# Attention over a paged cache: new values written in place by ScalarE and VectorE instead of copied between partitions by DMA

## The chip, the core and the metric

The kernel runs on one core of a Trainium2 chip. The metric is the device time of one execution in microseconds, median of 3 runs. A core has five engines with instruction streams of their own: TensorE (PE in the profile; its weight loads are PEld), VectorE (DVE), ScalarE (ACT), GpSimd (POOL) and SyncE (SP), which here only issues DMAs. They meet through semaphores. Each engine has a sequencer that works through the instruction stream: it computes register values, hands work to the engine's queue, and either waits for a semaphore itself or leaves the wait to the queued instruction.

## The reference

64 sequences of 32 tokens, width 512, go through four residual layers. Three are small conditional layers and FFNs; the fourth is attention followed by a low-rank FFN, and attention is where this change lies:

```python
q, k, v = x @ Wq.T, x @ Wk.T, x @ Wv.T          # 32 query heads, 8 key/value heads, 128 wide
q, k = rope(rmsnorm(q, q_norm_w), pos), rope(rmsnorm(k, k_norm_w), pos)
kc, vc = k_cache[block_table], v_cache[block_table]   # 16 pages of 32: 512 old positions
scores = q @ concat([kc, k]).T * SCALE           # 512 old + 32 new keys; old ones masked by length
o = softmax(scores) @ concat([vc, v])            # 512 old + 32 new values
y = o @ Wo.T
```

Each sequence thus attends to 512 cached positions and to its own 32 new tokens. The value product has four 128-row pieces of old values and one 32-row piece of new values.

## The kernel before, in words

Everything before attention takes about 555 us and is not touched. Attention (function `attention`, lines 806 to 1422) works in 64 rounds: 4 passes `hp`, each over 2 key/value heads, times 16 tiles `n` of 4 sequences (128 tokens). A round has 8 steps `j`: sequence `b = j // 2` and head `v = j % 2`; `m = 8 n + j` counts steps. The order of every engine's work is written out by hand in a function `step`, and semaphores count what is done.

In step `j`, TensorE does `weigh` of the step before (12 matmuls with old values, 3 with new ones), `score` of the step two ahead, `turn_probs` (transposes of its probabilities), `turn_keys` (transposes of the keys three ahead), and then a piece of other work: in steps 0, 1 and 2 a projection of the next tile (12 matmuls of 512 columns; key and value first, then the two halves of the queries), in step 3 the transposes of the new keys (line 1376), in 4 and 5 those of the queries, in 4 to 7 the output product of the tile before. ScalarE takes exponentials, the upper half of each probability (`prob_hi`; numbers are kept as a sum of two f16 halves), the evacuations of transposes (`pt_evac`, lines 1108 and 1109; `kt_evac`), and squares for the norm. VectorE takes the masked maxima (`scores`: the copy of line 1155, then 1156), the lower half of each probability (`prob_lo`, line 1170), and rotary products (`rope`). GpSimd gathers the cached pages (`gather`: 4 DMAs of 1 MB a round) and ends the rotation (`rotate`: lines 985 to 992).

New values arrive in PSUM bank `PB[0]` with sequence `b` on partitions 32 b to 32 b + 31. ScalarE writes their upper half into `VH` (line 1087), VectorE the lower half (line 1207), both 128x256, in step 1 for the next tile. SyncE then copies, for each of the 4 sequences, 32 partitions of `VH` to partitions 96 to 127 of `VN` (`copy_values`, line 895); partitions 0 to 95 of `VN` stay zero. That piece multiplies the last 128 columns of the probability row: 96 old columns, which meet zeros, and the 32 new ones. `VN` has one buffer per sequence, so a copy waits until the round before has used it (`pv_mm`). `weigh` waits for it on `vn_in[b]`.

SyncE's stream also holds the weight loads of the next pass (`load_w`: 2, 4 and 4 DMAs of 512 KB for key/value, query and output weights). At the end of a pass these stand between the copies: the output weights after `wo_mm`, and right behind them the four copies for the next tile.

Of the kernel before, what the change touches and what calls it, by code (L numbers as in the profile page):

```python
# [16 lines left out]
F16 = mybir.dt.float16  # L17
I32 = mybir.dt.int32
ALU = mybir.AluOpType
# [786 lines left out]
def attention(nc, a, dram, res, banks, halves, Y):  # L806
# [21 lines left out]
    with ExitStack() as ctx:  # L828
        def sb(name, shape, dt):
# [9 lines left out]
        PH = sb("PH", [P, 2, 2, CL + S], F16)  # L839
# [10 lines left out]
        VH = sb("VH", [P, 2, 2, 2 * HD], F16)  # L850
        VN = sb("VN", [P, BT, 2, 2 * HD], F16)
# [16 lines left out]
                 "kn_lo qt_hi qt_lo sn_ev mnew_ok y_add kv_in0 kv_in1 kv_in2 kv_in3 vn_in0 vn_in1 vn_in2 vn_in3 "  # L868
# [3 lines left out]
        vn_in = [s[f"vn_in{b}"] for b in range(BT)]  # L872
# [6 lines left out]
        with nc.Block() as block:  # L879
            @block.sync  # L880
            def _(sp):
# [5 lines left out]
                def new_values(n, b, first):  # L887

                    if b == 0:
                        sp.wait_ge(s["vh_lo"], n + 1)  # L890
                    if not first:
                        sp.wait_ge(s["pv_mm"], n * J - J + 2 * b + 2)
# [9 lines left out]
                sp.wait_ge(s["vn_zero"], 1)  # L902
                for b in range(BT):
                    new_values(0, b, True)
                    copy_values(0, b)
                new_values(1, 0, False)
                copy_values(1, 0)
                for b in range(1, BT):
                    new_values(1, b, False)
                    copy_values(1, b)  # L910

                def two(n):

                    for i in range(2):
                        for b in range(BT):
                            new_values(n + i, b, False)
                            copy_values(i, b)

                with sp.Fori(0, HP - 1) as hp:
                    with sp.Fori(1, NT // 2 - 1) as k:
                        two(hp * NT + 2 * k)
                    for b in range(BT):
                        new_values(hp * NT + (NT - 2), b, False)
                        copy_values(0, b)
                    sp.wait_ge(s["kv_mm"], hp * NT + NT)
                    load_w(hp + 1, WKV_RANGE, "wkv_in")
                    for b in range(BT):
                        if b == 1:  # L930
                            sp.wait_ge(s["q_mm"], hp * (2 * NT) + 2 * NT)
                            load_w(hp + 1, WQ_RANGE, "wq_in")
                        new_values(hp * NT + (NT - 1), b, False)
                        copy_values(1, b)
                    for b in range(BT):
                        new_values(hp * NT + NT, b, False)
                        copy_values(0, b)
                    sp.wait_ge(s["wo_mm"], hp * NT + NT)
                    load_w(hp + 1, WO_RANGE, "wo_in")
                    for b in range(BT):  # L940
                        new_values(hp * NT + (NT + 1), b, False)
                        copy_values(1, b)
                with sp.Fori(1, NT // 2) as k:
                    two(2 * k + (HP - 1) * NT)
                for b in range(BT):
                    sp.wait_ge(vn_in[b], 16 * NR)

            @block.gpsimd
            def _(pool):
# [45 lines left out]
                pool.memset(VN[:, :, :, :], 0.0).then_inc(s["vn_zero"], 1)  # L995
# [55 lines left out]
            def _(act):  # L1051
# [25 lines left out]
                def slot(n, j, nn):  # L1077

                    if j == 0:
                        squares(nn, 0)  # L1080
                        if not isinstance(nn, int):
                            for b in range(BT):
                                act.wait_ge(vn_in[b], nn * 16 - 16)
                        if isinstance(nn, int):
                            act.activation(VH[:, nn % 2, 0, :], PB[0][:, 2 * HD:], ACT.Copy, scale=1.0 / WS).then_inc(s["vh_hi"], 1)
                        else:
                            act.activation(VH[:, ds(nn % 2, 1), 0, :], PB[0][:, 2 * HD:].unsqueeze(1), ACT.Copy, scale=1.0 / WS).then_inc(s["vh_hi"], 1)
# [10 lines left out]
                def prob_hi(m, j):  # L1098
# [3 lines left out]
                    act.activation(PH[:, j % 2, 0, :], SS[:, j % 2, :], ACT.Copy, scale=st[:, j % 2, 4:5]).then_inc(s["ph_hi"], 1)  # L1102
# [42 lines left out]
            def _(dve):  # L1145
# [22 lines left out]
                def prob_lo(m, j):  # L1168
                    dve.wait_ge(s["ph_hi"], m + 1)
                    dve.scalar_tensor_tensor(PH[:, j % 2, 1, :], SS[:, j % 2, :], st[:, j % 2, 4:5], PH[:, j % 2, 0, :],  # L1170
# [29 lines left out]
                def slot(n, j, nn):  # L1200
                    if j == 0:
                        dve.wait_ge(s["vh_hi"], nn + 1)
                        if isinstance(nn, int):
                            dve.scalar_tensor_tensor(VH[:, nn % 2, 1, :], PB[0][:, 2 * HD:], 1.0 / WS, VH[:, nn % 2, 0, :],
                                                     ALU.mult, ALU.subtract).then_inc(s["vh_lo"], 1)
                        else:
# [78 lines left out]
            def _(pe):  # L1285
# [406 lines left out]
```

## Time and profile before

| | |
|---|---|
| median of 3 runs | 3044.91 us (3041.35 to 3046.58) |
| profiled execution | 3042.99 us, of which span 3041.2 us |
| mean granted TensorE clock | 0.966 of full speed |
| TensorE busy | 2732.7 us, 90% of the span |
| VectorE, ScalarE, GpSimd busy | 72%, 69%, 38% |
| copies `VN<-VH` | 256 DMAs of 32 KB, median 1.8 us from issue to landing, at most 9.1 |
| attention | from about 560 to 2970 us of the span |

The busy share of TensorE is near its limit in attention and does not say what a wait costs; for that one reads the rows in which TensorE sat idle, what ended each, and how long one round takes. A matmul's row shows its start and its latency: matmuls overlap, so the next one starts well before the row's duration is over.

### The profile page before, as it was taken

How to read it: one execution, taken by the hardware profiler on the slowest of the kernel's cores; microseconds unless marked ns; L12 is line 12 of the kernel's file. 1: busy time of each engine (PE TensorE's matmuls, PEld its weight loads, DVE VectorE, ACT ScalarE, POOL GpSimd, SP SyncE). 2: the span in 40 equal slices, each digit the busy share in tenths (PEclk: the TensorE clock that was granted, in tenths of full speed). 3: DMA queues.
4: the chain of work that ended last, by engine and by line, in shares of the span. 5: the costliest groups of instructions: out<-in, count | busy, mean ns of one | idle time of the engine just before them, and what ended most of it. 6: DMA issues, size and time to landing. Idle time of an engine off the chain costs nothing. (4 is left out here: it accounts for less than half of the span.)

```text
span 3041.2 us, 86515 instructions
## 1 busy us (share of the span) xinstructions
PE 2732.7 (90%) x27500; PEld 1822.3 (60%) x27500; DVE 2187.8 (72%) x6029; ACT 2085.4 (69%) x5577; POOL 1163.0 (38%) x1735
## 2 busy tenths in 40 slices
PE   1778778699999999899999998999999899999997
PEld 1344444366666666666666666666666666666663
DVE  5666666577777777677777776777777677777764
ACT  4545545377777777677777776777777677777772
POOL 4010110244444444344444444444444344444422
PEclk7899889799999999999999999999999999999999
DMA  4546545633333343333333433333334433333324
GB/s 176 187 144 212 169 156 170 226 116 114 114 119 122 117 161 119 130 126 114 119 123 114 155 122 131 116 114 126 116 114 155 141 114 114 121 121 120 121 86 135
DMA packets 116658, 408.20 MB, mean 134 GB/s; under 512 B 16338, under 2 KB 41234, under 8 KB 83090
## 3 DMA queue, kind: packets, MB, share of 16 engines
q0 software_dynamic: 38720, 273.17, 26.4%
q1 hardware_dynamic: 77906, 134.63, 13.4%
q8 instruction: 16, 0.26, 0.0%
q14 instruction: 16, 0.13, 0.0%
HBM read 352.17 MB, written 47.19 MB: 131 GB/s over the span
## 5 line engine op out<-in xcount | busy, mean ns | idle before, releaser
L1102 ACT ACTIVATE PH<-SS,st 128x544 f16<-128x544 f32 x512 | 382.6, 747 | 153.3 <-DVE st L1166 153.2
L1155 DVE COPY SS<-SN 128x32 f32<-128x32 f32 x512 | 183.9, 359 | 404.2 <-PE bank L100 383.2
L98 PE MATMUL bank<-PT,KV 128*128 128x128 f16 x2048 | 373.5, 221 | 82.9 <-ACT PT L1109 60.8
L1170 DVE SCALAR_TENSOR_TENSOR PH<-SS,st,PH 128x544 f16<-128x544 f32 x512 | 440.9, 861 | 1.2 <-ACT PH L1102 1.2
L1060 ACT ACTIVATE SS<-SS,st 128x544 f32<-128x544 f32 x512 | 390.1, 762 | 0.0
L1156 DVE CUSTOM_DVE_ANT_0 SS<-bank,MK,mnew 128x512 f32<-128x512 f32 x512 | 380.4, 743 | 0.0
L1316 PEld LDWEIGHTS bank<-ident,PH 128*128 128x128 f16 x4096 | 286.1, 98 | 147.4 <-issue 54.6
L1108 ACT ACTIVATE PT<-bank 128x512 f32<-128x512 f32 x512 | 302.9, 592 | 103.9 <-PE bank L1317 103.8
L99 PE MATMUL bank<-PT,KV 128*128 128x128 f16 x2048 | 371.5, 220 | 0.0
L100 PE MATMUL bank<-PT,KV 128*128 128x128 f16 x2048 | 371.5, 220 | 0.0
L1316 PE MATMUL bank<-ident,PH 128*128 128x128 f16 x4096 | 342.4, 220 | 6.4 <-DVE PH L1170 1.3
L1074 ACT ACTIVATE junk<-bank 128x128 f32<-128x128 f32 x640 | 177.3, 277 | 237.6 <-PE bank L100 221.9
L1295 PE MATMUL bank<-ident,KV 128*128 128x128 f16 x4096 | 315.2, 220 | 0.7 <-ACT KT L1056 0.7
L1056 ACT ACTIVATE KT<-bank 128x512 f32<-128x512 f32 x512 | 310.0, 606 | 6.7 <-PE bank L1295 6.4
L966 POOL DMA_INDIRECT KV<-kv_split,ic x256 | 266.5, 1041 | 112.5 <-issue 111.5
L965 POOL TENSOR_TENSOR mark<-power 128x1 f32<-128x1 f32 x256 | 74.7, 292 | 605.6 <-PE bank L100 595.4
L98 PE MATMUL bank<-W,x3T 128*128 128x512 f16 x768 | 294.2, 383 | 13.1 <-DMA W<-w_split 13.1
L99 PE MATMUL bank<-W,x3T 128*128 128x512 f16 x768 | 293.8, 383 | 0.0
L100 PE MATMUL bank<-W,x3T 128*128 128x512 f16 x768 | 293.6, 382 | 0.0
L98 PEld LDWEIGHTS bank<-PT,KV 128*128 128x128 f16 x2048 | 200.6, 98 | 146.9 <-ACT PT L1109 88.4
L1295 PEld LDWEIGHTS bank<-ident,KV 128*128 128x128 f16 x4096 | 252.8, 99 | 1.5 <-ACT KT L1056 1.0
L985 POOL TENSOR_TENSOR TK<-TK,T 128x256 f32<-128x256 f32 x64 | 46.4, 725 | 515.8 <-DVE T L1198 515.8
(279 smaller groups left out, 7631.5 us busy)
## 6 DMA issues: line engine op xcount, KB each, us to landing
bg_raw<-in_bulk SPq DMA_DIRECT2D x75, 512.0 KB, 4.2
w_split<-bg_split SPq DMA_DIRECT2D x80, 256.0 KB
W<-w_split SPq DMA_DIRECT2D x40, 512.0 KB, 5.5
kv_split<-bg_split SPq DMA_DIRECT2D x128, 128.0 KB
VN<-VH SPq DMA_DIRECT2D x256, 32.0 KB, 1.8
YT<-in_x SPq DMA_DIRECT2D x5, 1024.0 KB, 6.4
x_rows<-X SPq DMA_DIRECT2D x4, 1024.0 KB, 4.3
KV<-kv_split,ic POOLq DMA_INDIRECT x256, 5.8
```

The source lines that it names most:

```text
L98: pe.matmul(psum, left(0), right(0), start=first, stop=False, skip_group_check=True)
L99: pe.matmul(psum, left(0), right(1), start=False, stop=False, skip_group_check=True)
L100: return pe.matmul(psum, left(1), right(0), start=False, stop=last, skip_group_check=True)
L966: pool.indirect_dma_start(KV[:, b, :, :].rearrange("p c n -> p (c n)"), None, kv_rows, bass.IndirectOffsetOnAxis(ic[:, b:b + 1], 0)).then_ ...
L1056: act.activation(KT[:, j % 2, :, :].rearrange("p h k -> p (h k)").bitcast(F32), KTB[:, :], ACT.Copy).then_inc(s["kt_ev"], 1)
L1060: act.activation(SS[:, j % 2, :], SS[:, j % 2, :], ACT.Exp, bias=st[:, j % 2, 1:2], scale=SC, accum_out=st[:, j % 2, 2:3]).then_inc(s["exp ...
L1102: act.activation(PH[:, j % 2, 0, :], SS[:, j % 2, :], ACT.Copy, scale=st[:, j % 2, 4:5]).then_inc(s["ph_hi"], 1)
L1108: act.activation(PT[:, j % 2, :, 0:CL].bitcast(F32), PTB[:, :].rearrange("p (h k) -> p h k", h=2), ACT.Copy).then_inc(s["pt_ev"], 1)
L1156: dve.tensor_tensor_reduce(SS[:, j % 2, 0:CL], SB[j % 2][:, :], MK[:, j // 2, :], 1.0, mnew[:, j:j + 1], ALU.add, ALU.max, st[:, j % 2, 0: ...
L1170: dve.scalar_tensor_tensor(PH[:, j % 2, 1, :], SS[:, j % 2, :], st[:, j % 2, 4:5], PH[:, j % 2, 0, :], ALU.mult, ALU.subtract).then_inc(s[ ...
L1295: last = pe.transpose(halves[2][:, (h * CC + c) * P:(h * CC + c + 1) * P], KV[:, b, c, k0:k0 + HD], res["ident"][:, :])
L1316: pe.transpose(halves[3][:, (h * CC + c) * P:(h * CC + c + 1) * P], PH[:, j % 2, h, c * P:(c + 1) * P], res["ident"][:, :])
```

## The change

`VN` gets two buffers and is written directly. For sequence `b`, ScalarE and VectorE write the 32 partitions that hold it, at 32 b, into buffer `n % 2`; the other 96 partitions of that operand were zeroed once and are never written. So one instruction over 128 partitions becomes four over 32, on both engines. `VH`, the copies, and the four semaphores `vn_in` are gone; SyncE's stream keeps the weight loads alone. `weigh` now waits for `vh_lo` at a value computed from `n`, and addresses `VN` through a register. The probability row is 640 columns instead of 544, zero beyond the 32 new ones, and the last transpose takes the 128 columns from 512 - 32 b on, so that the new columns land on the partitions where that sequence's values stand. GpSimd zeroes 4096 columns of `VN` instead of 2048, and 4 x 96 of `PH`.

```diff
-        PH = sb("PH", [P, 2, 2, CL + S], F16)
+        PH = sb("PH", [P, 2, 2, CL + P], F16)
-        VH = sb("VH", [P, 2, 2, 2 * HD], F16)
-        VN = sb("VN", [P, BT, 2, 2 * HD], F16)
+        VN = sb("VN", [P, 2, BT, 2, 2 * HD], F16)
...
-                def copy_values(slot, b):
-                    sp.dma_start(VN[P - S:P, b, :, :], VH[S * b:S * b + S, slot, :, :]).then_inc(vn_in[b], 16)
...
                 with sp.Fori(0, HP - 1) as hp:
...
                     sp.wait_ge(s["wo_mm"], hp * NT + NT)
                     load_w(hp + 1, WO_RANGE, "wo_in")
-                    for b in range(BT):
-                        new_values(hp * NT + (NT + 1), b, False)
-                        copy_values(1, b)
...
-                pool.memset(VN[:, :, :, :], 0.0).then_inc(s["vn_zero"], 1)
+                pool.memset(VN[:, :, :, :, :], 0.0).then_inc(s["vn_zero"], 1)
+                pool.memset(PH[:, :, :, CL + S:], 0.0).then_inc(s["vn_zero"], 1)
...
                         if not isinstance(nn, int):
-                            for b in range(BT):
-                                act.wait_ge(vn_in[b], nn * 16 - 16)
...
-                            act.activation(VH[:, ds(nn % 2, 1), 0, :], PB[0][:, 2 * HD:].unsqueeze(1), ACT.Copy, scale=1.0 / WS).then_inc(s["vh_hi"], 1)
+                            act.wait_ge(s["pv_mm"], nn * J - J)
+                        for b in range(BT):
+                            q = slice(S * b, S * b + S)
+                            act.activation(VN[q, ds(nn % 2, 1), b, 0, :], PB[0][q, 2 * HD:].unsqueeze(1), ACT.Copy,
+                                           scale=1.0 / WS).then_inc(s["vh_hi"], 1)
...
-                            dve.scalar_tensor_tensor(VH[:, ds(nn % 2, 1), 1, :], PB[0][:, 2 * HD:].unsqueeze(1), 1.0 / WS,
-                                                     VH[:, ds(nn % 2, 1), 0, :], ALU.mult, ALU.subtract).then_inc(s["vh_lo"], 1)
+                        for b in range(BT):
+                            q = slice(S * b, S * b + S)
+                            dve.wait_ge(s["vh_hi"], nn * BT + b + 1)
+                            dve.scalar_tensor_tensor(VN[q, ds(nn % 2, 1), b, 1, :], PB[0][q, 2 * HD:].unsqueeze(1), 1.0 / WS,
+                                                     VN[q, ds(nn % 2, 1), b, 0, :], ALU.mult, ALU.subtract).then_inc(s["vh_lo"], 1)
...
-                        last = pe.transpose(halves[4 + j % 2][:, h * P:(h + 1) * P], PH[:, j % 2, h, CL + S - P:CL + S], res["ident"][:, :])
+                        last = pe.transpose(halves[4 + j % 2][:, h * P:(h + 1) * P], PH[:, j % 2, h, CL - S * b:CL - S * b + P], res["ident"][:, :])
...
-                        pe.wait_ge(vn_in[b], n * 16 + 16)
+                        pe.wait_ge(s["vh_lo"], n * BT + b + 1)
...
-                    mm3(pe, o, lambda h: VN[:, b, h, v * HD:(v + 1) * HD],
+                    mm3(pe, o, lambda h: VN[:, ds(n % 2, 1), b, h, v * HD:(v + 1) * HD].rearrange("p o d -> p (o d)"),
```

TensorE's stream in step 7 before, from the end of `turn_keys` to the next `score` (`weigh` of step 6; `a_` names are semaphores, REGISTER_ALU and ISA are the sequencer's own instructions):

```order
L1322 REGISTER_ALU
L98 MATMUL bank4<-PT,KV 128x128 [waits a_vn_in3,a_pt_ev]
...
L98 MATMUL bank4<-PT,VN 128x128
L99 MATMUL bank4<-PT,VN 128x128
L100 MATMUL bank4<-PT,VN 128x128
L1300 REGISTER_ALU
L98 MATMUL bank1<-KT,QT 128x512 [waits a_ttr,a_qt_lo,a_kt_ev]
```

The same place in the changed kernel:

```order
L1276 REGISTER_ALU
L1278 REGISTER_ALU [waits a_pt_ev]
L98 MATMUL bank4<-PT,KV 128x128 [waits a_vh_lo]
...
L98 ISA
L98 MATMUL bank4<-PT,VN 128x128
L99 MATMUL bank4<-PT,VN 128x128
L100 ISA
L100 MATMUL bank4<-PT,VN 128x128
L1253 REGISTER_ALU
L98 MATMUL bank1<-KT,QT 128x512 [waits a_ttr,a_qt_lo,a_kt_ev]
```

Two register instructions stand in front of the products with new values in each step, 16 a round. In steps 3, 5 and 7 the wait for `pt_ev` has moved from the first matmul to a register instruction of the sequencer, because the count of `vh_lo` has to be computed first.

VectorE's stream in step 1 before, from the lower half of the probabilities to the rotation of the new keys:

```order
L1170 SCALAR_TENSOR_TENSOR PH<-SS,st,PH 128x544 [waits a_ph_hi]
L1266 TENSOR_SCALAR MK<-iota2,lcol 128x512 [waits a_lc_ok]
L1207 ISA [waits a_vh_hi]
L1207 REGISTER_ALU
L1207 SCALAR_TENSOR_TENSOR VH<-bank6,VH 128x256
L1190 ISA
```

And in the changed kernel, up to the second of four:

```order
L1125 SCALAR_TENSOR_TENSOR PH<-SS,st,PH 128x544 [waits a_ph_hi]
L1219 TENSOR_SCALAR MK<-iota2,lcol 128x512 [waits a_lc_ok]
L1159 REGISTER_ALU
L1160 ISA [waits a_vh_hi]
L1160 REGISTER_ALU
L1160 SCALAR_TENSOR_TENSOR VN<-bank6,VN 32x256
L1159 REGISTER_ALU
L1160 ISA [waits a_vh_hi]
L1160 SCALAR_TENSOR_TENSOR VN<-bank6,VN 32x256
```

One evacuation became four, each with its own wait; what follows (the rotation, then the sums and the next step's copy) keeps its order. ScalarE's stream at its place in step 1 changes in the same way.

## Rows read from the trace of the kernel before

**Rows 1.** Waits, 700 to 2900 us (who waited for what: us, times, longest).
```profile
PE bank L98 <- ACT PT L1109: 52.9, 119, 0.5
PE bank L98 <- DMA VN<-VH: 22.1, 3, 7.9
PE bank L98 <- issue: 12.6, 59, 0.3
```
**Rows 2.** Timeline, SP's queue and PE at 1224 us (start, us, what [idle before]).
```profile
1223.97 2.89 SPq L884 DMA_DIRECT2D W<-w_split  x4
1227.08 44.13 SPq L895 DMA_DIRECT2D VN<-VH  x8
...
1235.83 0.29 PE L98 MATMUL bank<-PT,KV 128*128 128x128 f16 x1 [6.96 <-DMA VN<-VH]
```
**Rows 3.** Stretch after it: PE, PEld, DVE, ACT, POOL busy, clock, DMA.
```profile
1235.83:1240.60 4.77, 4.77 (x36) 3.94 (x37) 1.52 (x6) 1.52 (x4) 0.00 (x0) 0.50 0.00 0
```
**Rows 4.** Timeline, PE: line 1376, once a round, in four rounds.
```profile
1204.89 0.39 PE L1376 MATMUL bank<-identf,TK 128*128 128x128 f32 x2
...
1250.93 0.39 PE L1376 MATMUL bank<-identf,TK 128*128 128x128 f32 x2
...
1506.20 0.39 PE L1376 MATMUL bank<-identf,TK 128*128 128x128 f32 x2
...
1542.67 0.39 PE L1376 MATMUL bank<-identf,TK 128*128 128x128 f32 x2
```
**Rows 5.** Timeline, ACT in steps 1 and 2 of a round.
```profile
1531.16 0.38 ACT L1087 ACTIVATE VH<-bank 128x256 f32 x1
1531.44 0.27 ACT L1116 ACTIVATE OT<-bank 128x128 f32 x1
...
1535.45 0.28 ACT L1074 ACTIVATE junk<-bank 128x128 f32<-128x128 f32 x1 [1.21 <-PE bank L100]
```
**Rows 6.** Timeline, DVE in steps 1 and 2 of the same round.
```profile
1534.02 0.42 DVE L1207 SCALAR_TENSOR_TENSOR VH<-bank,VH 128x256 f32 x1
1534.36 0.41 DVE L1196 TENSOR_TENSOR TK<-bank,tab 128x256 f32<-128x256 f32 x1
...
1536.79 0.18 DVE L1155 COPY SS<-SN 128x32 f32<-128x32 f32 x1 [1.36 <-PE bank L100]
```
**Rows 7.** Timeline, POOL and DVE in steps 1 to 5 of the round before.
```profile
1498.87 0.72 POOL L985 TENSOR_TENSOR TK<-TK,T 128x256 f32<-128x256 f32 x1 [7.52 <-DVE T L1198]
...
1506.47 1.04 POOL L992 TENSOR_TENSOR TQ<-TQ,rstd 128x512 f32<-128x512 f32 x1
...
1510.01 1.28 POOL L985 TENSOR_TENSOR TQ<-TQ,T 128x512 f32<-128x512 f32 x1
...
1506.64 1.46 DVE L1170 SCALAR_TENSOR_TENSOR PH<-SS,st,PH 128x544 f16<-128x544 f32 x1
...
1509.98 1.36 DVE L1155 COPY SS<-SN 128x32 f32<-128x32 f32 x1
...
1512.40 0.77 DVE L1170 SCALAR_TENSOR_TENSOR PH<-SS,st,PH 128x544 f16<-128x544 f32 x1
```
**Rows 8.** Timeline, PE in steps 5 to 7, and ACT in step 7.
```profile
1513.42 0.38 PE L1316 MATMUL bank<-ident,PH 128*128 128x128 f16 x4
...
1516.37 0.38 PE L98 MATMUL bank<-W,OT 128*128 128x512 f16 x1
...
1520.50 0.23 PE L98 MATMUL bank<-PT,KV 128*128 128x128 f16 x1 [0.41 <-ACT PT L1109]
...
1520.17 0.27 ACT L1109 ACTIVATE PT<-bank 128x128 f32<-128x128 f32 x1
```
**Rows 9.** Instructions of line 98: the sequencer's (ns min/median/max, first and last start).
```profile
L98 PEldq FUSED_REGOPS  x760: 46/46/113, 69.9 to 2932.3; - x190
```
**Rows 10.** Timeline, PE before the first round.
```profile
576.50 0.61 PE L98 MATMUL bank<-W,x3T 128*128 128x512 f16 x1 [4.46 <-DMA W<-w_split]
```
**Rows 11.** Line 966, the gather issued at 1225.6 us.
```profile
DMA to landing us min/median/max: 8.7/8.7/8.7
```

More of the change, by code:

```diff
@@ L871, in attention @@
         kv_in = [s[f"kv_in{b}"] for b in range(BT)]
-        vn_in = [s[f"vn_in{b}"] for b in range(BT)]
         KTB, PTB, PB = banks[2], banks[3], [banks[6], banks[7]]
@@ L901, in _ @@
                 load_w(0, WO_RANGE, "wo_in")
-                sp.wait_ge(s["vn_zero"], 1)
-                for b in range(BT):
[L904 to L909, printed above, removed]
-                    copy_values(1, b)
-                def two(n):
-                    for i in range(2):
-                        for b in range(BT):
-                            new_values(n + i, b, False)
-                            copy_values(i, b)
-                with sp.Fori(0, HP - 1) as hp:
[L922 to L926, printed above, removed]
+                with sp.Fori(0, HP - 1) as hp:
                     sp.wait_ge(s["kv_mm"], hp * NT + NT)
                     load_w(hp + 1, WKV_RANGE, "wkv_in")
[L929 to L937, printed above, removed]
+                    sp.wait_ge(s["q_mm"], hp * (2 * NT) + 2 * NT)
+                    load_w(hp + 1, WQ_RANGE, "wq_in")
                     sp.wait_ge(s["wo_mm"], hp * NT + NT)
                     load_w(hp + 1, WO_RANGE, "wo_in")
-                    for b in range(BT):
-                        new_values(hp * NT + (NT + 1), b, False)
[L942 to L946, printed above, removed]
+                for name, pieces in (("wkv_in", WKV_RANGE), ("wq_in", WQ_RANGE), ("wo_in", WO_RANGE)):
+                    sp.wait_ge(s[name], HP * len(pieces) * 16)
             @block.gpsimd
@@ L1077, in slot @@
                 def slot(n, j, nn):
+                    first = isinstance(nn, int) and nn == 0
                     if j == 0:
                         squares(nn, 0)
+                        if first:
+                            act.wait_ge(s["vn_zero"], 2)
                         if not isinstance(nn, int):
-                            for b in range(BT):
-                                act.wait_ge(vn_in[b], nn * 16 - 16)
-                        if isinstance(nn, int):
-                            act.activation(VH[:, nn % 2, 0, :], PB[0][:, 2 * HD:], ACT.Copy, scale=1.0 / WS).then_inc(s["vh_hi"], 1)
-                        else:
-                            act.activation(VH[:, ds(nn % 2, 1), 0, :], PB[0][:, 2 * HD:].unsqueeze(1), ACT.Copy, scale=1.0 / WS).then_inc(s["vh_hi"], 1)
+                            act.wait_ge(s["pv_mm"], nn * J - J)
[3 more added lines that the diff above has]
+                                           scale=1.0 / WS).then_inc(s["vh_hi"], 1)
                     if j in (1, 2):
@@ L1308, in turn_probs @@
                 def turn_probs(m, j):
+                    b = j // 2
                     pe.wait_ge(s["prob"], m + 1)
```

18 lines of the change are left out of this document (4 added, 14 removed).

## The prediction

> **What bounds the kernel now.** I read the waits of the whole stretch between 700 and 2900 us first, then the timeline at the longest of them, then the length of single rounds, and last the timelines of the other engines in a round without a long wait.
>
> The waits show TensorE as the bound: it sits idle for little else than three causes [rows 1]. ScalarE's evacuation of the transposed probabilities is late 119 times, by under 0.5 us; something on its own sequencer ends a wait of 0.2 us once a round; and three times it waits for a copy `VN<-VH`, 22.1 us together. The timeline shows why there are three: after the last tile of a pass SP issues four weight loads of 512 KB and then the copies of the next tile, so these stand in the queue behind 2 MB, and the product with new values starts 6.96 us late [rows 2]. That wait has an aftermath. The granted clock over the following 4.8 us is 0.50 [rows 3], the 1.2 GHz level, which TensorE had fallen to while it stood still; work of 2.4 us at full speed takes 4.8.
>
> The length of a round checks this from outside. Line 1376 comes once a round, so two starts give its length: 1542.67 - 1506.20 = 36.47 us without such a wait, 1250.93 - 1204.89 = 46.04 with it [rows 4]. The excess is 9.57 us: 6.96 of waiting and 2.61 of slow clock and restart.
>
> **The change part by part.** The sum is made against the profiled execution, 3042.99 us.
>
> *Copies and their wait.* Nothing in the new stream puts new values behind weights, so the three waits go: 22.1 + 3 x 2.61 = 29.9 us. What is late next at that place? The load of the output weights is issued where it was, after `wo_mm`, and is wanted in step 4, some 15 us after its start. The gather issued at 1225.6 us lands 8.7 us later, at 1234.3 [rows 11]; its keys are wanted just before line 1376, which without the excess comes at 1250.93 - 9.57 = 1241.4. Both have about 7 us to spare, so I take the whole 29.9. Bounds: 29.9, and 9 if each of the three found another wait of 7 us.
>
> *Four evacuations for one.* ScalarE's 128x256 evacuation holds the engine 1531.44 - 1531.16 = 0.28 us, VectorE's 1534.36 - 1534.02 = 0.34 [rows 5, 6]. The columns stay 256, so I price each 32-row one the same: 3 x 0.28 = 0.84 more on ScalarE and 3 x 0.34 = 1.02 on VectorE a round; upper end 0.1 us more for each, for register work. (Lower end zero, if fewer rows are cheaper.) ScalarE then waits 1.21 us for TensorE's projection [rows 5], which covers 0.84. VectorE's next wait is 1.36 [rows 6]; it loses 1.02, and 0.18 more because the upper half of the probabilities comes 0.84 later than now, when it came just early enough. 1.20 against 1.36 is covered, barely. TensorE asks for the result of that step only after the next transposes of keys, where it has over a us left. So at first hand: nothing. Without cover this would be 0.84 to 1.2 us in each of 62 rounds, 52 to 74 us.
>
> *What the shift does on VectorE and GpSimd.* This is the part that no row gives directly. Line 1170 of VectorE takes 0.77 us when alone and 1.46 when GpSimd's line 992 is running; the copy of line 1155, 0.18 alone [rows 6], takes 1.36 while GpSimd's 985 runs [rows 7]: one stands until the other is done. The Trainium skill (SBUF — State Buffer, Who interferes with whom) states this as a lock: GpSimd's port pair is VectorE's second, a VectorE instruction with two SBUF inputs is blocked for the whole of a GpSimd one that reads SBUF, and the first to issue wins. These rows agree with it, and by that rule a shift of 1.2 us changes who wins, in either direction; that is weighed as rivals below. I walk it through with the durations of rows 7. GpSimd's rotation of the new keys starts 1.20 later and now lies over VectorE's copy in step 2, which costs VectorE 0.4 to 0.8 there, inside a cover of the same kind. The next rotation (985, then 992) starts 0.9 to 1.4 later: 985 now covers the copy in step 3 (0.4 to 0.9 lost), but 992 comes after line 1170 instead of across it (0.69 won). Net at the end of step 3: 0.3 earlier to 0.2 later. TensorE waits there 12.6 / 59 = 0.2 us a round [rows 1]. In step 4 the copy of 1.36 is free, and the lower half of the probabilities, for which TensorE stands 1513.42 - (1512.40 + 0.77) = 0.25 us in step 5 [rows 7, 8], comes up to that much earlier or not at all, by who gets the port. From -0.3 to +0.2 and from -0.25 to 0 I take a third of what could be won, -0.08 a round: 62 x -0.08 = -5 us. Bounds for both places: -0.55 to +0.35 with a chain I have not seen.
>
> *Register work on TensorE.* A register instruction of its sequencer takes 46 ns [rows 9]; 16 more a round are 0.74 us, 46 us over 62 rounds if all of it shows. I take nothing: where one already stands in front of a matmul right behind 15 short ones, in step 6, that matmul shows no idle time [rows 8], so the sequencer is ahead of the engine there.
>
> *The wait that moved.* In step 7 TensorE waits for ScalarE's last evacuation: it ends at 1520.17 + 0.27 = 1520.44, and the first product starts at 1520.50 [rows 8], 0.06 later, as the wait sits in the queued matmul and all behind it is queued too. In the changed stream the sequencer itself waits there. How long it takes from a semaphore that the sequencer waits for shows in step 5: line 1170 is done at 1513.17 and the transposes start at 1513.42, 0.25 later [rows 7, 8], with two sequencer instructions in between. So the price lies between 0 and 0.19; with one instruction in place of two I take 0.15, 62 x 0.15 = +9.3 us. The same move in steps 3 and 5 finds the evacuation done by then. Behind the waiting instruction stand 15 products and the next score; nobody else waits for them but what waits now.
>
> *The rest.* The larger zeroing delays GpSimd by some 0.5 us before the first round, and the four evacuations lie on the way to the first rotation; TensorE waits 4.46 us for weights there [rows 10], which hides both. SyncE's stream and the DMA queues lose 256 small transfers that nobody else waited for: nothing.
>
> Sum: 3042.99 - 29.9 - 5 + 9.3 = 3017.4 us for the profiled execution. The median of the runs stands 1.9 above it, so the forecast is **3019 us**.
>
> **The rivals.**
> 1. *The port decides against the kernel.* Place: step 2 to 5 on VectorE. For it: 1.20 us of delay against a cover of 1.36, and two collisions that arise. Against it: two that go. (By the rule of the Trainium skill cited above, either is as likely.) With +0.35 a round in place of -0.08: 3019 + 62 x 0.43 = 3046.
> 2. *The port decides for it.* Both waits of TensorE (0.3 and 0.25) go: 3019 - 62 x 0.47 = 2990. For it: these waits hang on exactly the blocked instructions. Against it: new ties in step 4.
> 3. *Slower: register work shows on TensorE.* Place: ahead of the new-value products in every step; price up to 0.74 us a round, so 3019 + 46 = 3065. It decides from 29.9 / 62 = 0.48 us a round on. For it: where the sequencer has just been released by a wait it starts with no lead, as in step 7. Against it: the row in step 6, and that products take longer each than their dispatch.
> 4. *The wait is replaced.* Gather or output weights come late at the three places, 7 us each with slow clock: 3019 + 3 x 9 = 3046. Against it: the spare 7 us above.
>
> That the change does not do what it says is no rival: no copy is left to wait for.
>
> **How the numbers follow.** Forecast 0.68, with its own range 3006 to 3032 (the moved wait from 0 to 0.19, the port from -0.25 to +0.15 a round); rival 1 0.08, rival 2 0.12, rival 3 0.06, rival 4 0.06. The range for 8 in 10 reaches down half way to rival 2 and up almost to rivals 1 and 4: 2998 to 3042. What a measurement of this kernel can tell from no change is about 0.2%, 6 us. Faster by more: the forecast, rival 2, and the milder part of 1 and 4, 0.83; no change: the rest of 1 and 4, 0.11; slower: rival 3, 0.06.
>
> **What the changed profile would show.** Right: no wait of TensorE of several us after 700, a clock of 1.00 throughout, all rounds within a few tenths of each other, some 36.4 to 36.7 us long. The moved wait shows as a gap of about 0.2 between ScalarE's evacuation and the first product of step 7. The walk shows in lines 1155 and 1170: the long ones should be in steps 2 and 3 instead of 3 and 4. ScalarE's and VectorE's idle time before step 2 should shrink to 0.4 and 0.2 and stay above zero. Wrong: rounds of 37 us and more, with idle time of TensorE put down to its sequencer (rival 3) or to VectorE (rival 1), or a wait for a DMA at the three ends of a pass (rival 4).

## The result and the profile after

The changed kernel takes **3100.22 us** (median of 6 runs, 3093.75 to 3102.48) against 3043.68 for the kernel before (6 runs, 3039.45 to 3046.69): ratio 1.0183, 95% interval 1.0170 to 1.0196. It is 57 us slower; the forecast was 3019, range 2998 to 3042.

In the waits between 700 and 2900 us, the copy that ended three waits of TensorE [rows 1] is gone, as is the short wait put down to its sequencer. Two new causes stand in their place, both VectorE's:

```profile
PE bank L1270 <- DVE PH L1125: 67.8, 115, 0.6
PE bank L98 <- ACT PT L1064: 56.0, 116, 0.5
PE bank L98 <- DVE KN L1167: 18.7, 58, 0.3
```

Line 1270 is the transposition of the probabilities (1316 before), line 1125 the lower half of the probabilities (1170 before). 115 waits in 58 rounds are two a round. Per round TensorE now waits (67.8 + 56.0 + 18.7) / 58 = 2.46 us; before, without the copies, it was (52.9 + 12.6) / 59 = 1.11 [rows 1].

The length of a round says the same from outside. The timeline of TensorE, line 1330 (1376 before), once a round, and under it the window of the whole stretch (busy time of PE, PEld, DVE, ACT and POOL, then granted clock, DMA share, GB/s):

```profile
1342.14 0.39 PE L1330 MATMUL bank<-identf,TK 128*128 128x128 f32 x2
...
1380.05 0.39 PE L1330 MATMUL bank<-identf,TK 128*128 128x128 f32 x2
```

```profile
700.00:2900.00 2200.00, 2055.64 (x22158) 1419.33 (x22156) 1832.19 (x5106) 1690.28 (x4817) 990.48 (x1452) 1.00 0.34 118
```

A round is 37.91 us here (37.90 in the median of all) where an ordinary one was 36.47 [rows 4], and none is 46 any more; the clock of the stretch is 1.00. So the expected 30 us came, and 1.43 us more in each of 62 rounds, 89 us, went: 3043.7 - 30 + 89 = 3103, against 3100 measured.

Where the 1.43 begins is seen in step 1. ScalarE and then VectorE, timelines of the changed kernel:

```profile
1368.43 1.56 ACT L1041 ACTIVATE VN<-bank 32x256 f32 x4
1370.02 0.28 ACT L1071 ACTIVATE OT<-bank 128x128 f32 x1
```

```profile
1369.08 0.18 DVE L1110 COPY SS<-SN 128x32 f32<-128x32 f32 x1 [2.08 <-PE bank L100]
...
1370.59 0.29 DVE L1130 SCALAR_TENSOR_TENSOR OT<-bank,OT 128x128 f32 x1 [0.48 <-ACT OT L1071]
...
1371.67 0.35 DVE L1219 TENSOR_SCALAR MK<-iota,lcol 128x512 bf16<-128x512 f16 x1
1371.93 1.77 DVE L1160 SCALAR_TENSOR_TENSOR VN<-bank,VN 32x256 f32 x4
1373.73 0.42 DVE L1151 TENSOR_TENSOR TK<-bank,tab 128x256 f32<-128x256 f32 x1
...
1374.90 0.58 DVE L1110 COPY SS<-SN 128x32 f32<-128x32 f32 x1
...
1376.54 1.21 DVE L1125 SCALAR_TENSOR_TENSOR PH<-SS,st,PH 128x544 f16<-128x544 f32 x1
...
1379.27 1.82 DVE L1110 COPY SS<-SN 128x32 f32<-128x32 f32 x1
```

ScalarE's four evacuations hold it 1370.02 - 1368.43 = 1.59 us, not 4 x 0.28 = 1.12; VectorE's hold it 1373.73 - 1371.93 = 1.80, not 1.36. VectorE also waits 0.48 for ScalarE. From the copy of step 1 to the rotation of the new keys it needs 1373.73 - 1369.08 = 4.65 us; in the kernel before 1534.36 - 1531.71 = 2.65, from the row below to the rotation in [rows 6]:

```profile
1531.71 0.18 DVE L1155 COPY SS<-SN 128x32 f32<-128x32 f32 x1 [2.08 <-PE bank L100]
```

That is 2.00 late, and the copy of step 2, which had waited 1.36 for TensorE [rows 6], follows without a wait. GpSimd meanwhile:

```profile
1374.72 0.73 POOL L937 TENSOR_TENSOR TK<-TK,T 128x256 f32<-128x256 f32 x1 [9.53 <-DVE T L1153]
...
1376.56 0.61 POOL L944 TENSOR_TENSOR TK<-TK,rstd 128x256 f32<-128x256 f32 x1
...
1378.64 1.09 POOL L918 DMA_INDIRECT KV<-kv_split,ic  x1 [0.49 <-issue]
1379.77 1.28 POOL L937 TENSOR_TENSOR TQ<-TQ,T 128x512 f32<-128x512 f32 x1
...
1385.24 1.29 POOL L937 TENSOR_TENSOR TQ<-TQ,T 128x512 f32<-128x512 f32 x1
```

Each long row of VectorE lies over one of these: 0.58 over the addition of the keys, 1.21 over their multiplication, 1.82 over the gather and the next addition, and it ends (1381.09) with that addition (1381.05). In step 4 the copy is held once more, until the addition of 1385.24 is done:

```profile
1384.81 1.76 DVE L1110 COPY SS<-SN 128x32 f32<-128x32 f32 x1
```

This is so in nearly every round. Over 700 to 2900 us the mean copy (second number behind the bar, ns) takes 663 in the changed kernel and 364 in the one before:

```profile
L1110 DVE COPY SS<-SN 128x32 f32<-128x32 f32 x464 | 307.6, 663 | 180.0 <-PE bank L100 155.1 <-DVE mnew L1179 17.3
```

```profile
L1155 DVE COPY SS<-SN 128x32 f32<-128x32 f32 x475 | 172.9, 364 | 374.0 <-PE bank L100 354.2 <-DVE mnew L1226 17.9
```

With 8 copies a round that is 2.4 us more; the lower halves of the probabilities (833 ns in place of 862) give back 0.2. VectorE is late from step 2 on, and in steps 4 and 5 TensorE stands for the probabilities, in step 4 also for the keys:

```profile
1383.17 0.38 PE L1270 MATMUL bank<-ident,PH 128*128 128x128 f16 x4 [0.60 <-DVE PH L1125]
...
1384.66 0.39 PE L98 MATMUL bank<-W,OT 128*128 128x512 f16 x1 [0.32 <-DVE KN L1167]
```

Theory 1: the four evacuations for one delay VectorE by more than its cover, and GpSimd's rotations then lie on its copies. Theory 2: register work and the moved wait on TensorE. The experiments take the parts away one by one.

### The profile page after: what moved, and what is told of

It is laid out like the page before. It is cut to its first block and busy times, and to the rows that moved or that the text cites. A ratio compares the mean times of both kernels' runs of the same rounds, so it can differ in the third digit from the quotient of the medians.

```text
span 3099.5 us, 87889 instructions
## 1 busy us (share of the span) xinstructions
PE 2732.4 (88%) x27500; PEld 1816.2 (59%) x27500; DVE 2413.9 (78%) x6221; ACT 2175.2 (70%) x5769; POOL 1190.7 (38%) x1736
## 5 line engine op out<-in xcount | busy, mean ns | idle before, releaser
L1110 DVE COPY SS<-SN 128x32 f32<-128x32 f32 x512 | 334.8, 654 | 202.2 <-PE bank L100 175.5
L1125 DVE SCALAR_TENSOR_TENSOR PH<-SS,st,PH 128x544 f16<-128x544 f32 x512 | 425.7, 831 | 6.8 <-ACT PH L1057 1.7
L917 POOL TENSOR_TENSOR mark<-power 128x1 f32<-128x1 f32 x256 | 48.5, 189 | 562.0 <-PE bank L100 551.6
```

The lines of the kernel that those rows point to most:

```text
L1110: dve.tensor_copy(SS[:, j % 2, CL:CL + S], SN[:, j, :]).then_inc(s["sn_cp"], 1)
L1125: dve.scalar_tensor_tensor(PH[:, j % 2, 1, 0:CL + S], SS[:, j % 2, :], st[:, j % 2, 4:5], PH[:, j % 2, 0, 0:CL + S], ALU.mult, ALU.subtrac ...
```

## The experiments

**The copies alone.** The kernel before, with four copies moved ahead of a load:

```diff
+                    for b in range(BT):
+                        new_values(hp * NT + (NT + 1), b, False)
+                        copy_values(1, b)
                     sp.wait_ge(s["wo_mm"], hp * NT + NT)
                     load_w(hp + 1, WO_RANGE, "wo_in")
-                    for b in range(BT):
-                        new_values(hp * NT + (NT + 1), b, False)
-                        copy_values(1, b)
```

> The kernel before with one move in SyncE's stream: at the end of a pass the four copies of the next tile but one are issued ahead of the load of the output weights instead of behind it. Nothing on the other engines changes. The theory that the three waits for a copy cost what the rows say (3 x 9.97 us of excess length of a round) expects no wait of several us after 700 us, rounds of 36.4 to 36.5 us throughout and a time of 3044 - 30 = 3014 us, 3010 to 3018. The rival, that the output weights or something else then come late at the same places, expects rounds of 40 us and more to remain there and 3030 to 3044 us.

Measured: 3012.51 us, ratio 0.9904 (0.9887 to 0.9920), rounds of 36.47. Waits of TensorE:

```profile
PE bank L98 <- ACT PT L1109: 53.9, 121, 0.5
PE bank L98 <- issue: 12.7, 59, 0.3
```

The three waits were worth 30.9 us, where the prediction had 29.9. Three moved lines have all of the change's gain.

**One evacuation in place of four.** The changed kernel, on each engine:

```diff
-                        for b in range(BT):
-                            q = slice(S * b, S * b + S)
-                            act.activation(VN[q, ds(nn % 2, 1), b, 0, :], PB[0][q, 2 * HD:].unsqueeze(1), ACT.Copy,
-                                           scale=1.0 / WS).then_inc(s["vh_hi"], 1)
+                        act.activation(VN[:, ds(nn % 2, 1), 0, 0, :], PB[0][:, 2 * HD:].unsqueeze(1), ACT.Copy,
+                                       scale=1.0 / WS).then_inc(s["vh_hi"], 1)
...
-                        pe.wait_ge(s["vh_lo"], n * BT + b + 1)
+                        pe.wait_ge(s["vh_lo"], n + 1)
...
```

> The changed kernel with a single 128x256 evacuation on ScalarE and a single one on VectorE in the place of four 32x256 each, all into the operand of the first sequence, so that the product with new values is taken with wrong or zero values. Everything else of the change stays, TensorE's register work and its moved wait too. Theory 1 (the four evacuations for one delay VectorE past its cover and push GpSimd's rotations onto VectorE's copies) expects rounds to fall from 37.90 to 36.3 to 36.7 us and a time of 3010 to 3025 us. Theory 2 (register work or the moved wait on TensorE) expects rounds of 37.9 us and 3095 to 3103 us.

Measured: 3007.28 us, 3 below the range expected, ratio 0.9876 (0.9859 to 0.9892), rounds of 36.47. The register work that picks the operand is still in it, and the round is to 0.01 us that of the kernel with moved copies, which has none.

The moved wait, however, is not in it, other than was expected. The count of `vh_lo` is n + 1 here and needs no computing at that place, so in step 7 the first product waits for `pt_ev` itself again. It starts (TensorE, then ScalarE) 1362.70 - (1362.38 + 0.27) = 0.05 us after the evacuation, as it did in the kernel before (0.06, rows 8):

```profile
1362.70 0.23 PE L98 MATMUL bank<-PT,KV 128*128 128x128 f16 x1 [0.41 <-ACT PT L1062]
```

```profile
1362.38 0.27 ACT L1062 ACTIVATE PT<-bank 128x128 f32<-128x128 f32 x1
```

In the changed kernel, where a register instruction of the sequencer waits, it is 1395.80 - (1395.40 + 0.27) = 0.13, and TensorE's idle time there is 0.48 in place of 0.41:

```profile
1395.80 0.23 PE L98 MATMUL bank<-PT,KV 128*128 128x128 f16 x1 [0.48 <-ACT PT L1064]
```

```profile
1395.40 0.27 ACT L1064 ACTIVATE PT<-bank 128x128 f32<-128x128 f32 x1
```

So the moved wait costs 0.07 us a round, 4 us in all, of the 1.43; what this run takes away is the four evacuations and this.

**Register work.** A fixed operand for TensorE (`lambda h: res["ident"][:, :]` in place of the register's choice), and in another kernel fixed addresses for all eight evacuations (`VS[q, 0, :]`, `VS[q, 1, :]`):

> The changed kernel in which TensorE's product with new values reads a fixed 128x128 operand (the identity) instead of the one that a register picks, so its sequencer has no register work there; the product's value is wrong. Theory 1 (the four evacuations) expects rounds of 37.8 to 37.9 us and 3092 to 3103 us. Theory 2 (register work on TensorE, 16 x 46 ns a round) expects rounds to fall by up to 0.74 us, to 37.2 us, and 3050 to 3060 us.

> The changed kernel in which the four evacuations of ScalarE and the four of VectorE go into a small fixed buffer, so that no register picks their address; the product with new values reads zeros. Their number and their 32x256 shape stay. In the changed kernel they follow each other 0.43 us (ScalarE) and 0.45 us (VectorE) apart where 0.28 and 0.34 was priced. If the register work makes the difference, the spacing falls to 0.28 and 0.34, VectorE's delay from about 2.0 to 1.2 us, and the round to 36.5 to 37.2 us, 3012 to 3057 us. If the number alone matters, the spacing stays above 0.4 and the round stays at 37.7 to 37.9 us, 3088 to 3103 us.

Measured: 3101.36 us (ratio 1.0188, 1.0171 to 1.0205) and 3099.83 us (1.0181, 1.0164 to 1.0198), rounds of 37.89 and 37.90. Neither register work costs anything that can be told from the spread. In the second kernel the evacuations still take 1.55 and 1.77 us for four, so registers are not what spaces them.

**Which engine's four?**

> The changed kernel with ScalarE's four evacuations as they are and a single 128x256 one on VectorE, so the lower half of the new values is left out for three of four sequences. In the changed kernel ScalarE's four take 1.59 us where one takes 0.28, and VectorE's evacuation of the output then waits 0.48 us for ScalarE. Theory 1, read as a delay of VectorE against its cover of 1.36 us: VectorE is late by some 0.5 us, which is covered, so rounds of 36.4 to 36.8 us and 3008 to 3030 us. If it is ScalarE's delay that costs the time (1.31 us against its cover of 1.21), rounds of 37.5 us and more and 3070 to 3100 us.

> The changed kernel with VectorE's four evacuations as they are and a single 128x256 one on ScalarE; the new values of three of four sequences are wrong. VectorE's four take 1.80 us where one takes 0.34, 1.46 more, against a cover of 1.36; nothing delays its evacuation of the output. Theory 1 as a threshold: rounds of 36.5 to 37.1 us and 3010 to 3050 us, between the kernel with one evacuation each (3007 us) and the changed one. If VectorE's four alone cost all of it: 37.7 to 37.9 us and 3085 to 3100 us. If ScalarE's do: 36.4 us and 3005 to 3012 us.

Measured: ScalarE's four alone 3007.97 us (ratio 0.9876, 0.9852 to 0.9901), rounds of 36.47: no loss. VectorE's alone 3068.22 us (1.0072, 1.0054 to 1.0089), rounds of 37.38, above the 36.5 to 37.1 expected. The second keeps the moved wait and its 0.07, the first does not. Without it, apart they cost 0 and 0.84 us a round, together 1.36: not a sum of parts but something that begins at a threshold.

**GpSimd's long instructions cut short.** Both kernels with:

```diff
-pool.tensor_tensor(t, t, t2, ALU.add).then_inc(s["turned"], 1)
+pool.tensor_tensor(t[:, 0:1], t[:, 0:1], t2[:, 0:1], ALU.add).then_inc(s["turned"], 1)
...
-pool.tensor_tensor(th, th, rstd[:, h0:h0 + nh].unsqueeze(2).to_broadcast([P, nh, HD]), ALU.mult).then_inc(s["roped"], 1)
+pool.tensor_tensor(t[:, 0:1], t[:, 0:1], rstd[:, h0:h0 + 1], ALU.mult).then_inc(s["roped"], 1)
...
```

> The changed kernel in which GpSimd's two long instructions of a rotation (the addition and the multiplication by the normaliser) work on one column instead of 256 or 512, so queries and keys are not rotated or normalised; constants are scaled down to keep the values small. VectorE's copies then never run beside a long GpSimd instruction of a rotation; the gathers' own work stays. If the collisions make the loss, rounds fall to 36.2 to 36.7 us and 3000 to 3025 us, no longer than in the kernel before with the same edit but for its three waits. If VectorE's direct lateness in step 2 (2.0 us against a cover of 1.36, 0.66 uncovered) makes it, the round stays some 0.6 us longer than in the kernel before with the same edit: 37.0 to 37.4 us, 3045 to 3070 us.

> The kernel before with the same edit of GpSimd's rotation (its two long instructions on one column, constants scaled down, so queries and keys are not rotated). It is the base for the changed kernel with that edit. Both theories expect ordinary rounds of 36.0 to 36.5 us, three rounds 9 to 10 us longer, and 3020 to 3045 us.

Measured: changed 2964.81 us (ratio to the unedited kernel before 0.9736, 0.9719 to 0.9752), rounds of 35.88; before 2991.98 us (0.9828, 0.9812 to 0.9845), ordinary rounds of 35.81. Both came out lower than expected: GpSimd's long instructions cost the kernel before 0.66 us a round too. With this edit the change gains 27 us, nearly all of the three waits. VectorE's timeline in the changed kernel with the edit:

```profile
1354.09 0.18 DVE L1110 COPY SS<-SN 128x32 f32<-128x32 f32 x1 [2.08 <-PE bank L100]
...
1358.72 0.42 DVE L1151 TENSOR_TENSOR TK<-bank,tab 128x256 f32<-128x256 f32 x1
...
1359.89 0.20 DVE L1110 COPY SS<-SN 128x32 f32<-128x32 f32 x1
```

It is as late as ever, 1358.72 - 1354.09 = 4.63 us, and the copy of step 2 has no cover either. But it takes 0.20, and the round is 0.07 us above its base in place of 1.43; the moved wait, which this kernel has and its base has not, accounts for that 0.07. Lateness is the trigger; what makes it a loss is GpSimd's long instructions.

The edit also lets GpSimd deliver its own results earlier, which could have been the gain instead. The waits speak against that: between 700 and 2900 us of the changed kernel VectorE never waits for GpSimd, and TensorE once, for 1.7 us.

**Why does a 32-row evacuation cost more than one of 128 rows?** Four of 128 rows (`VN[:, ds(nn % 2, 1), b, 0, :]`), then four on the first and four on the second 32 rows (`q = slice(0, S)`, `q = slice(S, 2 * S)`):

> The changed kernel with four evacuations a round on each engine, but each of all 128 rows instead of its sequence's 32, so the operands hold other sequences' values beside their own. It asks what sets the price of one: with 32 rows they follow each other 0.40 us (ScalarE) and 0.45 us (VectorE) apart, where a single one of 128 rows held its engine 0.28 and 0.34. If the few rows make them dearer, the spacing falls to 0.28 and 0.34 and the round to 36.5 to 37.2 us, 3010 to 3055 us. If a following operation of the same kind cannot begin before the one ahead has ended (0.38 and 0.42 us of duration), the spacing stays at 0.40 and 0.45, the round at 37.9 us and the time at 3095 to 3103 us.

> The changed kernel with all four evacuations of each engine on rows 0 to 31, so the new values of three of four sequences are left out. If the number of rows sets the price, the four follow each other 0.40 us (ScalarE) and 0.45 us (VectorE) apart as in the changed kernel, with rounds of 37.9 us and 3095 to 3103 us. If it is a start at another row than 0, or the change of it from one instruction to the next, they follow 0.28 and 0.34 us apart as with 128 rows, with rounds of 36.9 us and 3035 to 3045 us.

> The changed kernel with all four evacuations of each engine on rows 32 to 63, so the new values of three of four sequences are left out. If any start at another row than 0 sets the price, the spacing is 0.40 and 0.45 us and the round 37.9 us or more. If it is the change from one instruction to the next, the spacing within the four is 0.28 and 0.34 us, with a longer step only before the first and behind the last of them, rounds of 36.9 to 37.3 us and 3035 to 3065 us.

Measured: 3041.19 us (ratio 0.9992, 0.9983 to 1.0001), 3039.57 (0.9983, 0.9974 to 0.9992) and 3072.20 (1.0089, 1.0074 to 1.0104); rounds of 36.92, 36.88 and 37.42; the last is above the 36.9 to 37.3 us and 3035 to 3065 us expected. (In these three VectorE waits for the last of ScalarE's four each time. In the changed kernel ScalarE is done at 1370.02, ahead of VectorE's first at 1371.93, so that does not set the price.) ScalarE, then VectorE, with all four on the first 32 rows:

```profile
1377.57 1.15 ACT L1041 ACTIVATE VN<-bank 32x256 f32 x4
1378.63 0.25 ACT L1071 ACTIVATE OT<-bank 128x128 f32 x1
```

```profile
1380.54 1.40 DVE L1160 SCALAR_TENSOR_TENSOR VN<-bank,VN 32x256 f32 x4
1381.87 0.40 DVE L1151 TENSOR_TENSOR TK<-bank,tab 128x256 f32<-128x256 f32 x1
```

1.06 and 1.33 us for four; four of 128 rows take 1.05 and 1.33, so a quarter of the rows costs no less. VectorE with all four on the second 32 rows:

```profile
1399.59 0.35 DVE L1219 TENSOR_SCALAR MK<-iota,lcol 128x512 bf16<-128x512 f16 x1
1399.97 1.42 DVE L1160 SCALAR_TENSOR_TENSOR VN<-bank,VN 32x256 f32 x4
1401.42 0.42 DVE L1151 TENSOR_TENSOR TK<-bank,tab 128x256 f32<-128x256 f32 x1
```

Ahead of the four, 0.38 us pass from the start of the mask's instruction to the first of them, where the changed kernel, whose first one begins at row 0, shows 0.26 (1371.67 to 1371.93); behind them the four take 1.45 in place of 1.33. So 0.12 us is paid where the first row changes from one instruction to the next, on the way there and on the way back, and nothing within the four. In the changed kernel it changes four times a round on each engine: 1.59 - 1.06 = 0.53 us on ScalarE, 1.80 - 1.33 = 0.47 on VectorE.

The rounds can now be set against VectorE's time from the copy of step 1 to the key rotation, each the difference of two starts in its timeline:

| kernel | copy to rotation, us | round, us | moved wait in it |
|---|---|---|---|
| one evacuation each | 2.65 | 36.47 | no |
| four on ScalarE alone | 3.18 | 36.47 | no |
| four each, first 32 rows | 3.65 | 36.88 | yes |
| four on VectorE alone | 4.11 | 37.38 | yes |
| four each, second 32 rows | 4.16 | 37.42 | yes |
| changed kernel | 4.65 | 37.90 | yes |
| changed, GpSimd's instructions short | 4.63 | 35.88 (base 35.81) | yes (base no) |

From 3.65 on each microsecond of delay is one of the round (1.02 for 1.00). With the moved wait a round without loss is 36.47 + 0.07 = 36.54; drawn back, the line meets it at 3.32. So by this estimate the round had 0.67 us of slack (0.53 of it is shown: four on ScalarE alone lose nothing), not the 1.36 that VectorE waits in step 2. It is GpSimd's long instructions that make it so small, since with these cut short 1.98 us of delay costs nothing beyond the moved wait.

**The zeros on the other side.** New values are evacuated once per engine, and the transposed probabilities are written into an operand that is zero outside the sequence's rows:

```diff
-                    act.activation(PT[:, j % 2, :, CL:CL + P].bitcast(F32), OB[j % 2][:, 0:P].rearrange("p (h k) -> p h k", h=2),
+                    q = slice(S * (j // 2), S * (j // 2) + S)
+                    act.activation(PTN[q, j % 2, j // 2, :, :].bitcast(F32), OB[j % 2][q, 0:P].rearrange("p (h k) -> p h k", h=2),
...
-                    mm3(pe, o, lambda h: VN[:, ds(n % 2, 1), b, h, v * HD:(v + 1) * HD].rearrange("p o d -> p (o d)"),
-                        lambda h: PT[:, j % 2, h, CL:CL + P], False, True).then_inc(s["pv_mm"], 1)
+                    mm3(pe, o, lambda h: VH[:, ds(n % 2, 1), h, v * HD:(v + 1) * HD].rearrange("p o d -> p (o d)"),
+                        lambda h: PTN[:, v, b, h, :], False, True).then_inc(s["pv_mm"], 1)
```

> A third arrangement: new values are evacuated once per engine (128x256) into an operand without padding, two in turn, and the zeros stand on the probabilities' side: ScalarE's evacuation of the transposed new-value columns writes only the 32 rows of its sequence into an operand that is zero elsewhere. There are no copies, four evacuations become one, and the wait for new values ahead of the products is gone. Theory 1 (four evacuations make the loss, the wait and the register work on TensorE nothing) expects rounds of 36.47 us and 3005 to 3014 us. If the wait that moved to TensorE's sequencer cost what was predicted, 0.15 us a round, this kernel would be some 9 us faster than the one with one evacuation that keeps it (3007 us): 2998 us. If ScalarE's narrow evacuation costs more than the full one, rounds of 36.7 us and more.

Measured: 3038.34 us (ratio 0.9983, 0.9974 to 0.9992), rounds of 36.84, so the third case, and neither 36.47 nor 2998 us. (The 2998 could not come: the kernel with one evacuation, from which it was reckoned, does not keep the moved wait.) ScalarE's timeline where the sequence is not the first:

```profile
1370.52 0.60 ACT L1062 ACTIVATE PT<-bank 128x512 f32<-128x512 f32 x1 [1.20 <-PE bank L1269]
1371.14 0.27 ACT L1064 ACTIVATE PTN<-bank 32x128 f32<-32x128 f32 x1
1371.44 0.60 ACT L1010 ACTIVATE KT<-bank 128x512 f32<-128x512 f32 x1
```

0.62 and 0.30 us from start to start. Where it is the first, on row 0:

```profile
1378.23 0.60 ACT L1062 ACTIVATE PT<-bank 128x512 f32<-128x512 f32 x1 [0.21 <-PE bank L1269]
1378.73 0.25 ACT L1064 ACTIVATE PTN<-bank 32x128 f32<-32x128 f32 x1
1378.88 0.57 ACT L1010 ACTIVATE KT<-bank 128x512 f32<-128x512 f32 x1
```

0.50 and 0.15. It is the same change of the first row, paid twice in six of eight steps and on the path to TensorE.

**VectorE's copy to ScalarE.** The 128x32 copy of a step's new scores is done by ScalarE ahead of a wait:

```diff
-                    dve.tensor_copy(SS[:, j % 2, CL:CL + S], SN[:, j, :]).then_inc(s["sn_cp"], 1)
+                    act.activation(SS[:, j % 2, CL:CL + S], SN[:, j, :], ACT.Copy).then_inc(s["sn_cp"], 1)
```

> The changed kernel, with the copy of a step's new scores (128x32) moved from VectorE to ScalarE, where it stands ahead of a wait for VectorE; VectorE runs a 128x1 multiplication in its place, which only carries the wait. The four evacuations stay. In the changed kernel this copy stands 0.4 to 1.6 us behind GpSimd's gather and rotation in three steps. If these collisions turn the lateness into the loss, rounds fall from 37.90 to 36.5 us or below and the time to 3015 us or below. If VectorE's lateness itself is the loss, rounds stay above 37.3 us, 3065 us and more. The 128x1 multiplication may be held up in the place of the copy: then 37.9 us and 3100 us.

> The arrangement with the zeros on the probabilities' side, with the copy of a step's new scores moved from VectorE to ScalarE as well. The kernel before with GpSimd's rotations cut short had rounds of 35.81 us against 36.47, so 0.66 us a round is the most that the collisions cost there. Theory 1 expects rounds of 35.8 to 36.4 us and 2967 to 3005 us. If ScalarE's eight more copies a round (some 0.15 us each) lie on the chain from scores to probabilities, rounds of 36.5 us and more.

> The kernel before with two remedies: the copies of the next tile but one ahead of the output weights, and the 128x32 copy of a step's new scores on ScalarE instead of VectorE, with a 128x1 multiplication on VectorE that carries the wait. In the arrangement with the zeros on the probabilities' side the second remedy took the round from 36.84 to 36.39 us. If VectorE's copy is what GpSimd holds up here too, rounds of 35.9 to 36.3 us and 2975 to 3002 us. If ScalarE's eight copies fall on the chain to TensorE, or nothing is to be had because TensorE's own work fills 36.47 us, rounds of 36.4 to 36.8 us and 3010 to 3035 us.

Measured, in this order: 3061.20 us (ratio 1.0064, 1.0048 to 1.0079), rounds of 37.23; 3013.11 (0.9904, 0.9889 to 0.9919), 36.39; 2998.04 (0.9848, 0.9835 to 0.9861), 36.17. In the changed kernel it wins back 0.67 of the 1.43 us, less than expected; the second kernel's time is above the 2967 to 3005 us expected. In the changed kernel the lower half of the probabilities now takes the collisions, 1030 ns on average (columns: busy, mean ns, idle ahead) where it had 833, and TensorE waits for GpSimd's queries as well:

```profile
L1139 DVE SCALAR_TENSOR_TENSOR PH<-SS,st,PH 128x544 f16<-128x544 f32 x473 | 487.4, 1030 | 11.7 <-ACT PH L1065 11.7
```

```profile
PE bank L1355 <- POOL TQ L945: 28.6, 59, 3.3
```

The third of these kernels, moved copies and ScalarE's score copy, beats both the kernel before (by 47 us, 3045.21 beside it) and the changed one (by 102). Its rounds are 0.30 shorter than those with the moved copies alone, and within what was expected; TensorE's waits there have one line left that comes every round:

```profile
PE bank L98 <- ACT PT L1117: 62.8, 125, 0.6
```

## Why the prediction was wrong, step by step

- *Copies and their wait, -29.9 us*: right. 30.9 with the moved copies; nothing came late in their place.
- *Four evacuations for one, "at first hand: nothing"*: this step failed, twice. "The columns stay 256, so I price each 32-row one the same" took the spacing to a next instruction of 128 rows, 0.28 and 0.34 us [rows 5, 6], for one that starts at another row. The rows gave the durations, 0.38 and 0.42, and these are about what an evacuation costs where its neighbour cannot overlap it: 1.59 / 4 = 0.40 and 1.80 / 4 = 0.45. VectorE's delay was 2.00 us in place of 1.20. With the price as predicted (all on the first rows) the delay is 1.00 and the round 36.88; the difference to 37.90 is 1.02 us a round, 63 us. The other failure is the cover: 1.36 is one wait of VectorE, not the slack of the round, some 0.67. Already the delay as priced was too long for it.
- *The port shift, -0.08 a round, bounds -0.55 to +0.35*: wrong in sign. At the predicted price, and without the moved wait, it is 36.88 - 36.54 = +0.34 a round, 21 us, at the upper bound. The walk looked at which collisions come and go and took a third of the gain. One collision that it let go stayed: "In step 4 the copy of 1.36 is free", but it took 1.76. Nor do the rows all agree with who issues first: the copy of line 1155 began 0.03 us ahead of GpSimd's addition [rows 7] and stood all the same, so the order of starts was no ground for a walk.
- *Register work on TensorE, 0*: right. *The moved wait, +9.3*: right in kind and within its bounds, twice too large. It is 0.07 a round, +4 us; the product of step 7 starts 0.13 after the evacuation, where a gap of about 0.2 was named as the sign, and the 0.25 of step 5 was no measure of it. Sum: -31 + 63 + 21 + 4 = +57, the measured difference.
- *The rest, 0*: nothing that the runs show speaks against it.
- *Rivals*: rival 1 had place and mechanism (VectorE and GpSimd in steps 2 to 5) but a quarter of the size: +0.35 a round, where 1.36 came. It rested on the same delay of 1.20. Rivals 3 and 4 did not show. Of the signs of a wrong forecast, rounds of 37 us and more with idle time of TensorE put down to VectorE is what came.

The missed price is a rule that could have been read: the Trainium skill (VectorE: DVE Perf Modes, Two Vector instructions with no wait between them) says that a Vector instruction whose input or output starts in another group of 32 partitions than the last one used in the same memory starts only after every earlier Vector instruction has finished. VectorE's rows agree: 0.45 us from start to start at 0.42 of duration in the changed kernel, 0.33 with all four on the first rows.

What stays open: which of the collisions in steps 2 to 4 is worth how much of the 1.36 us was not separated; only all of GpSimd's long rotation instructions at once, and VectorE's copy alone, were taken away.

## What to carry to other kernels

Price an added instruction by its duration, not by the distance to its neighbour, unless it reads and writes from the same first row as that neighbour; splitting one instruction over groups of rows multiplied its cost by more than the count (1.59 / 0.28 and 1.80 / 0.34, over 5 for 4). A wait of one engine is not the slack of the loop: follow the late engine through the next stages, above all where another engine holds it up, before calling a delay covered. And look first for the smallest edit that removes a wait: three lines in the order of the DMAs had all of this change's gain.

## What the runs showed of the hardware

- ScalarE behaves as VectorE does: a change of the first row costs it 0.12 to 0.15 us each way (0.62 against 0.50 us ahead of the narrow evacuation, 0.30 against 0.15 behind it), and 32 rows cost as much as 128 (1.06 and 1.05 us for four).
- A copy of VectorE that began 0.50 us before GpSimd's addition (1379.27 against 1379.77) nevertheless stood until that addition was done, 1.82 us for work of 0.18. The Trainium skill (SBUF — State Buffer, Who interferes with whom) gives the port to whichever of the two is issued first. Here the copy's row began during the gather's instruction ahead of the addition. The gather's instruction alone does not hold it: in the changed kernel with GpSimd's long instructions cut short, a copy that began 0.37 us into one took 0.21 (rows below, VectorE and GpSimd). So the start of a row does not tell who gets the port; what does is open.

```profile
1368.15 0.21 DVE L1110 COPY SS<-SN 128x32 f32<-128x32 f32 x1
```

```profile
1367.78 1.07 POOL L918 DMA_INDIRECT KV<-kv_split,ic  x1 [0.49 <-DVE T L1153]
```

- A wait moved from a queued matmul to TensorE's sequencer, with one register instruction, cost 0.07 us (0.13 against 0.06 from the end of the evacuation to the product).
- GpSimd's long instructions cost the kernel before as well: it loses 51 us (3043 to 2992) when they are cut short.
